# A four-layer cross network with a dense branch: transfers of the last layer's weights

## What was changed

The six whole tiles of L3 (0 to 5) were transferred in three pieces each (columns of chunks 0-1, 2-3, 4-5), tiles 6 to 9 in two pieces (one slab each) and tiles 10 and 11 in two (two slabs each). All of these now come in one transfer each; tiles 12 and 13 keep two. That is 18 transfers fewer. In memory a tile's rows then lie together over its whole width. `cuts` is as before, so the casts, the splits and the products are the same and in the same order, but the first cast of such a tile waits for its whole transfer.

```diff
-L3_LOADS = {**{t: 1 for t in range(6, 10)}, **{t: 2 for t in range(10, 14)}}
+L3_LOADS = {t: 2 for t in range(12, 14)}
...
-          cuts={**{t: TWOS for t in range(6)}, **L3_CUTS}, loads={**{t: TWOS for t in range(6)}, **L3_LOADS}, direct={17})]
+          cuts={**{t: TWOS for t in range(6)}, **L3_CUTS}, loads=L3_LOADS, direct={17})]
```

## The program it belongs to

```python
x = x0                                   # (1024, 2624): 41 parts of 64 columns
for i in range(4):
    x = x0 * (x @ Wc[i] + bc[i]) + x     # Wc: (4, 2624, 2624), float32
h = relu(x0 @ W0 + b0)                   # 1024 wide
for i in range(3):
    h = relu(h @ Wh[i] + bh[i])
return sigmoid(concat([x, h]) @ Wf + bf)
```

## Baseline

| what | value |
|---|---|
| time, median of 3 runs | 420.61 us (420.2 to 420.93) |
| the profiled execution: its own time | 423.5 us |
| its span, slowest core (core 1) | 421.7 us |
| spans of the 8 cores | 417.9 to 421.7 us (core 3: 421.5 us) |
| granted TensorE clock, mean | 0.972 on core 1, 0.980 to 0.984 on the others |
| PE, DVE, ACT busy | 91%, 79%, 65% of the span |
| read from HBM | 135.03 MB, 321 GB/s over the span |
| chain that ended last | PE 61%, DMA 29%, DVE 4%, ACT 3% |

### Its profile

One profiled execution on the slowest core, in us unless ns is written; L12 is line 12 of the kernel. 1 busy time (PEld: TensorE's weight loads), 2 busy tenths in 40 slices (PEclk: granted clock), 3 DMA queues, 4 the chain that ended last, 5 costly groups with the idle time before them and its releaser, 6 DMA issues.

```text
span 421.7 us, 4567 instructions; the slowest of 8 cores (417.9 to 421.7 us)
## 1 busy us (share of the span) xinstructions
PE 383.6 (91%) x1806; PEld 323.4 (77%) x1806; DVE 331.5 (79%) x241; ACT 274.1 (65%) x227; POOL 52.2 (12%) x37
## 2 busy tenths in 40 slices
PE   0777579999989999999998999999999898999997
PEld 0455258889868998999986998998987665888876
DVE  1577768678787897788997697797888798799796
ACT  2666556566564864868866565965776776676663
POOL 3888830000000000101110000200000000000000
PEclk9999779999998999999998999999999996999999
DMA  8999999999999999999999999999999999999990
GB/s 213 327 307 319 254 350 338 333 347 334 347 335 334 344 328 336 341 329 340 336 346 334 331 341 343 338 336 336 326 353 337 335 321 345 326 318 325 336 319 9
DMA packets 20446, 135.45 MB, mean 321 GB/s; under 512 B 2645, under 2 KB 3046, under 8 KB 9286
## 3 DMA queue, kind: packets, MB, share of 16 engines
q1 hardware_dynamic: 19502, 134.19, 95.1%
q0 software_dynamic: 896, 0.92, 1.4%
q10 hardware_dynamic: 28, 0.05, 0.0%
HBM read 135.03 MB, written 0.13 MB: 321 GB/s over the span
## 4 chain that ended last, share of the span: by engine, by line
PE 61%; DMA 29%; DVE 4%; ACT 3%; issue 1%; SPq 1%; ACTq 0%; DVEq 0%
PE ps L642 57%; DMA raw<-stream 29%; DVE w_lo L563 4%; ACT w_hi L449 3%; PE ps L593 1%; PE ps L600 1%; DVE x L491 1%; SPq L341 0%; PE ps L614 0%; PE ps L704 0%; PE ps L764 0%; PE ps L697 0%; DVE x L508 0%; PE ps L820 0%; SPq L314 0%
## 5 line engine op out<-in xcount | busy, mean ns | idle before, releaser
L563 DVE TENSOR_TENSOR w_lo<-raw,w_hi 128x2624 fp32r<-128x2624 f32 (+9 forms) x150 | 291.9, 1976 | 72.8 <-ACT w_hi L449 69.5
L449 ACT CAST w_hi<-raw 128x2624 fp32r<-128x2624 f32 (+9 forms) x150 | 243.0, 1645 | 97.1 <-DMA raw<-stream 94.4
L642 PE MATMUL ps<-w_hi,xT_hi 128*128 128x438 f32 (+3 forms) x252 | 60.6, 375 | 1.7 <-ACT w_hi L449 1.7
L642 PE MATMUL ps<-w_hi,xT_lo 128*128 128x438 f32 (+3 forms) x252 | 59.2, 369 | 0.0
L642 PE MATMUL ps<-w_lo,xT_hi 128*128 128x438 f32 (+3 forms) x252 | 58.2, 364 | 0.0
L642 PE MATMUL ps<-w_hi,x0T_hi 128*128 128x512 f32 (+4 forms) x194 | 57.2, 372 | 0.1
L642 PE MATMUL ps<-w_hi,x0T_lo 128*128 128x512 f32 (+4 forms) x194 | 56.3, 367 | 0.0
L642 PE MATMUL ps<-w_lo,x0T_hi 128*128 128x512 f32 (+4 forms) x194 | 51.1, 375 | 2.9 <-DVE w_lo L563 2.8
L642 PEld LDWEIGHTS ps<-w_hi,xT_hi 128*128 128x128 f32 (+1 forms) x252 | 45.8, 192 | 6.6 <-issue 4.0
L642 PEld LDWEIGHTS ps<-w_hi,xT_lo 128*128 128x128 f32 (+1 forms) x252 | 48.0, 195 | 2.9
L642 PEld LDWEIGHTS ps<-w_lo,xT_hi 128*128 128x128 f32 (+1 forms) x252 | 46.1, 189 | 4.2 <-DVE w_lo L563 1.5
(11 more groups left out here) (73 smaller groups left out, 185.9 us busy)
## 6 DMA issues: line engine op xcount, KB each, us to landing
raw<-stream SPq DMA_DIRECT2D x60, 1312.0 KB, 18.7
raw<-stream SPq DMA_DIRECT2D x23, 1024.0 KB, 16.6
raw<-stream SPq DMA_DIRECT2D x28, 512.0 KB, 16.7
raw<-stream SPq DMA_DIRECT2D x4, 1280.0 KB
raw<-stream SPq DMA_DIRECT2D x3, 656.0 KB
raw<-stream SPq DMA_DIRECT2D x2, 867.0 KB, 13.4
raw<-stream SPq DMA_DIRECT2D x6, 289.0 KB, 15.6
raw<-stream SPq DMA_DIRECT2D x2, 704.0 KB, 16.0
```

Source lines behind the costliest of these rows:

```text
L449: nc.scalar.copy(slot(w_hi, i, a, b), slot(raw, i, a, b)).then_inc(s_hi, 1)
L563: nc.vector.tensor_tensor(slot(w_lo, i, a, b), slot(raw, i, a, b), slot(w_hi, i, a, b), ALU.subtract).then_inc(s_lo, 1)
L642: return nc.tensor.matmul(ps[:, ph.bank0 + c, 0:n], st[where, pos, :], moving[where, a:a + n], start=start, stop=stop, skip_group_check=ph ...
```

## Timing with the edit

New time over old: 0.9977, so close to no change.

The changed kernel took 419.53 us against 420.49 us before (medians of 21 runs each); the ratio is 0.9977 with a 95% interval of 0.9967 to 0.9986, so it is faster by about 1.0 us.

What follows compares the result with a forecast made beforehand. In the last layer, transfers with full DMA engines bound core 3, TensorE alone core 1. Transfers gain 1.2 plus 0.2 us, lateness mostly hidden, core 1 wins 0.3 us; about 0.6 us counted: 420.0 us, range 418.5 to 421.7 us.

Steps and rivals of the forecast that it cites:

- short rows lower the rate of full DMA engines: Last layer, core 3: 347 GB/s with long rows, 309 GB/s with three-piece tiles, at equally full DMA engines.
- half of the gap: Share of core 3's rate gap between long rows and three-piece tiles estimated as due to the pieces, some 5%.
- the two terms: Last layer's transfers: six whole tiles in 1.2 us sooner, the blocks behind them perhaps 0.2 us more.
- the whole tiles' lateness is nearly hidden: Tile 11's first cast comes up to 1.8 us later, less 1.4 us gained; little or nothing reaches the end.
- TensorE had 0.9 us in hand: At tile 11 on core 1, TensorE's slack of about 0.9 us would absorb the later cast.
- The strongest case against: Rate independent of row length; late tiles 10 and 11 cost about 1 us: 421.6 us. Chance of slower overall 0.23.
- how much of the gain the slowest core shows: Core 1, held by TensorE, wins only some 0.3 us; overall 0.3 to 1.4 us, taken as about 0.6 us.

Runs made afterwards that it cites:

- the first four runs: Against the kernel before: tiles 0 to 11 cut by partitions, ratio 1.061; only casts late, 1.0015; six whole tiles alone, 0.9967; blocks alone, 1.0008.
- the later runs: Tiles 0 to 5 of the changed kernel in three runs, 1.0008 and 0.9994, or six, 1.0089; changed kernel again, 0.9958; three transfers cast late, 429.13 us.

## Afterwards

### Why the prediction was right, and where its sizes were off

**The main cause.** The kernel gained 1.0 us (420.49 to 419.53 us, ratio 0.9977) because the last layer's weights come in fewer and longer packets. The DMA engines are full there on every core, and each extra packet adds 2 to 9 ns to the same bytes. The queue's packets fell from 19,502 to 16,910, 162 for each of the 16 engines, and the data packets of the changed tiles took each engine 1.1 to 1.5 us less (43.2 to 43.5 us with short rows, 42.0 to 42.2 us with long ones). With the last layer's six whole tiles alone in one transfer each, the kernel took 0.9967 of the time before. On a chip with a lower TensorE clock the changed kernel took 427.79 us, and with the six tiles still in one transfer each but in three runs of columns for each partition it took 429.75 us, no better than the kernel before with 429.27 us. With six short runs, on a third chip, it took 1.0089 of the time before. So it is the length of the runs, not the number of transfers.

The Trainium skill, page "DMA: Bandwidth & Descriptors", section "Measured (HBM→SBUF, 128 partitions, SWDGE, issued from GpSimd)", puts the floor of small transfers at about 10.5 ns a packet. The packets of this kernel, issued from SyncE, agree in kind: those of 4 bytes took 9.0 ns, and an extra data packet costs 2 to 9 ns. The same page, section "Why small descriptors are slow (HBM only)", works out a fixed overhead for each packet at 256 bytes. The trace agrees that there is one, and shows that it still counts at several KB: going from rows of 2.3 and 4.1 KB to 8 and 10.5 KB was worth about 3% of the rate.

**That short rows lower the rate of full DMA engines: right.** The prediction read it from one core's windows, 347 GB/s with long rows and 309 GB/s with short ones, and put half of the gap down to the rows, some 5%. The eight cores went from 328 to 339 GB/s, 3%. The packet times of the kernel before and the changed one give 3.6% for the six tiles: 8 rows per engine and tile at 513.2 against 497.4 ns, with three 9 ns packets in place of one, are 4,133 against 3,988 ns. That is 0.9 us over six tiles where 1.2 us was forecast. For the blocks it is 0.5 us where 0.2 us was forecast: 48 rows of 8 KB per engine at 9.1 ns, and one 9 ns packet less for each of six tiles. The sum, 1.4 us, is what was forecast. That it is met so closely is partly luck: the two terms miss by 0.3 us in opposite directions, other pairs of traces give 1.1 to 1.5 us for the data packets, and the half of the gap was a choice. A window of 10 us is too short to read a few per cent from: on core 4 before, the low window was that of 360 to 370 us, at 303 GB/s, and the next one had 344 GB/s.

**That the whole tiles' lateness is nearly hidden: borne out, within the measurement.** With the transfers of before and only the casts made to wait for the whole tile, the kernel took 1.0015 of the time before (0.9997 to 1.0033), so 0.6 us with an uncertainty of 0.8 us. The prediction had it at little or nothing once the gain in rate is set against it. That TensorE had 0.9 us in hand, which the prediction gave as a reason, no run isolates. The strongest case against, that the blocks' lateness costs 1 us with nothing in return, did not come: the blocks alone in one transfer took 1.0008 (0.9990 to 1.0027). But no gain came at the end in that run either, though the blocks' DMA time fell by about 0.5 us.

**The step that was mis-sized: how much of the gain the slowest core shows.** The prediction took core 1, the slowest in the profile, to be held by TensorE alone, able to win only 0.3 us of the 1.4 us, and so counted 0.6 us in all. The kernel gained 1.0 us. The 0.3 us was read from one core of one execution, and that core was the exception. In the profile before it had its clock at 0.66 in the window of 350 to 360 us, where the other seven cores had the full clock (length, busy us of PE, PEld, DVE, ACT and POOL, clock, DMA share, GB/s):

```profile
350.00:360.00 10.00, 8.94 (x24) 6.18 (x24) 9.12 (x9) 6.92 (x7) 0.00 (x0) 0.66 1.00 336
```

That this put its TensorE behind the transfers is likely, but was not tested. The chains of the other seven cores went back to transfers that landed between 397.2 and 410.4 us, as here on cores 2 and 6 (start us, us, what):

```profile
382.45 19.44 DMA raw<-stream
```
```profile
387.93 18.62 DMA raw<-stream
```

And core 1 is not the slowest by rule: in 26 runs of the kernel before in which every core had a mean clock of 0.96 or more, each of the eight cores was the slowest at least once, and core 1 in five. That a core with such a chain gets the whole of what the transfers gain is an inference from the chains. The spans of the cores, over runs with such clocks, fit it: where the six tiles have long rows, the median of all cores falls by 1.2 us, and that of the slowest by 0.7 to 0.8 us. The first four of these kernels ran on one chip, the changed one apart from them:

| kernel | median of all cores, us | median of the slowest, us |
|---|---|---|
| before | 416.5 | 418.3 |
| casts late, rows short | 416.8 | 419.0 |
| blocks only | 416.4 | 419.0 |
| six tiles only | 415.3 | 417.5 |
| changed | 415.3 | 417.6 |

The predicted 420.0 us lay 0.6 us under the time then known, 420.61 us. The measured time lies well inside the range of 418.5 to 421.7 us. The direction and the mechanism of the rows held; which core sets the time did not, and the size at the end was 1.0 us where 0.6 us was forecast.

**What stays open.** The six tiles alone (0.9967, 0.9948 to 0.9986) and the whole change (0.9977, 0.9967 to 0.9986) can't be told apart, so it is not settled whether the blocks' part brings nothing or costs a little. How the DMA time saved and the lateness add up is inferred from 1.4 us saved in the packets and 1.0 us seen at the end; the 0.4 us between them is within what the lateness was measured to cost, but was not isolated. What makes a packet cost 2 to 9 ns is open too: the runs that cut the rows also moved them in memory, so the count of packets and their addresses were not varied apart.

### What to carry to other kernels

Where the DMA share stands at 0.99 to 1.00 and casts wait for transfers, count packets before counting transfers or bytes: each run of columns of each partition is a packet, and its 2 to 9 ns add up over thousands of them. Piecewise transfers buy an early start; here, giving it up cost 0.15% of the time, with an interval (-0.03% to 0.33%) that includes zero. Don't read who sets the pace from the one slowest core of one execution: look at several cores, and at whether that core lost its clock in some window.

### What the runs showed of the hardware that was not expected

Cutting a transfer by partitions was far worse here than cutting it by columns. Tiles 0 to 5 in three transfers of 48, 48 and 32 partitions, and tiles 6 to 11 in two of 64, took 446.5 us against 420.56 us of the kernel before (ratio 1.061). From 360 to 400 us the DMA share was 1.01 to 1.02 and the rate 225 GB/s, against 339 GB/s with one transfer for each tile. A packet of the same 10,504 bytes took 781 ns on average in place of 497 ns. It is not the uneven 48 alone: once only the transfers of 64 partitions were left, their packets of 8,192 bytes took 548 ns in place of 376 ns. That the destination's partitions are the reason was not isolated.

The Trainium skill, page "DMA: Bandwidth & Descriptors", section "Rules for kernel authors", says of two transfers to separate halves of the partitions that one should not bother, since both use the same 16 engines, and to use one transfer of 128. This run agrees with the advice, and shows that the split does more than fail to help: it costs a third of the rate.

TensorE's clock differed between the chips. On the chip of the first four runs the kernels had a mean granted clock of about 0.98 and the kernel before took 420.6 us. On the two of the later runs, executions had it at 0.90 to 0.92 on some or all cores, and the kernel before took 430.7 and 429.3 us. On the second of these the changed kernel kept its gain (0.9958, 0.9921 to 0.9996). The runs came one after another, so chip and time of the run are not told apart.
